# Attention scores with the two heads on the row halves of TensorE, in another order of blocks

## The diff under test

The keys of both heads stand together in one tile `kT` of 128 rows, and each head's product uses 64 of them, keys and queries; the zeroed halves and ScalarE's copy of keys are gone, and VectorE copies all 128 rows. The blocks are taken in the order 0 5 1 6 2 7 3 4, a wide one (0 to 3) and a narrow one in turn. A wide block has head 0 in `pair[0]` and head 1 in `pair[1]`; a narrow one has both in `pair[3]`, and its signs and its test for zero are one instruction for both heads. TensorE signals once for both heads, and waits for both tiles of the block two before. Both halves of a projection come in one go, behind the second and the fourth block. Behind the sixth and the eighth block, the third and fourth narrow one, two matmuls write `pair[2]` that nobody reads. The block whose signs VectorE takes straight from PSUM is block 7 alone, where it was one head of block 0 and one of block 7.

```diff
--- before.py
+++ after.py
@@ -67,24 +67,26 @@
 INPUT_AT, FIRST_VALUES_AT = 8, 12
 BLOCKS = 2 * SB
 
-QUERY_AT, QUERY_TAKEN_AT, KEY_AT, KEY_TAKEN_AT = (3, 4), 3, (7, 8), 8
-SIGNED = [n for n in range(BLOCKS) if n not in (0, 15)]
+ORDER = (0, 5, 1, 6, 2, 7, 3, 4)
+WIDE = SB // 2
+UNSIGNED = 7
+PROJECT_AT, QUERY_TAKEN_AT, KEY_TAKEN_AT = (1, 3), 3, 8
+WARM_AT = (5, 7)
 SCORE_CREDIT = 5
 MASK_SLOTS = 4
 
 
-def score_slot(n):
-
-    if n < SB:
-        return (0, 1, 3)[n % 3], 0
-    return (3, 0, 1)[(n - SB) // 2 % 3], n % 2 * 512
-
-
-def slot_before(n):
-
-    if n < SB:
-        return n - 3 if n >= 3 else (-5, -3, -1)[n]
-    return n - 6 if n >= SB + 6 else SB - 3 + (n - SB) // 2
+def score_slot(i, h):
+
+    return (h, 0) if i < WIDE else (3, h * 512)
+
+
+def signs_before(v, h=0):
+
+    return sum(2 if i < WIDE else 1 for i in ORDER[:v] if i != UNSIGNED) + h
+
+
+SIGNS = signs_before(SB)
 
 
 def build(nc, x, wq, wk, wvd, wvu, fq, fb, k1, k2, w_up, w_down, out):
@@ -125,7 +127,7 @@
         wqk = sb("wqk", [P, 2, NC, P], where=first)
         qT = sb("qT", [P, 2, S], where=first)
 
-        kz = gates[:, :, :].rearrange("p f t -> p (f t)")[:, 0:4 * S].rearrange("p (o h s) -> p o h s", o=2, h=2)
+        kT = gates[:, :, :].rearrange("p f t -> p (f t)")[:, 0:2 * S].rearrange("p (o s) -> p o s", o=2)
         on_diag = sb("on_diag", [P, MASK_SLOTS, P], where=first)
         sign = sb("sign", [P, MASK_SLOTS, S], BF16, where=first)
         masked = sb("masked", [P, MASK_SLOTS, S], where=first)
@@ -198,8 +200,7 @@
         wdT_ready = sem("wdT_ready")
         proj_ready = sem("proj_ready")
         q_taken = sem("q_taken")
-        k_taken = [sem(f"k_taken{h}") for h in range(2)]
-        keys_zeroed = sem("keys_zeroed")
+        k_taken = sem("k_taken")
         signs_ready = sem("signs_ready")
         scores_ready = sem("scores_ready")
         masked_ready = sem("masked_ready")
@@ -371,44 +372,44 @@
                 act.wait_ge(proj_ready, it * 2 + 1)
                 nc.scalar.mul(qT[:, odd, :], pair[2][:, :], -float(D) ** -0.5).then_inc(q_taken, 1)
 
-            def take_keys(it, odd):
-                act.wait_ge(proj_ready, it * 2 + 2)
-                act.wait_ge(keys_zeroed, 1)
-                nc.scalar.copy(kz[D:P, odd, 1, :], pair[2][D:P, :]).then_inc(k_taken[1], 1)
-
             def attend(p, last):
                 for b in range(B):
                     it, odd = p * B + b, b % 2
 
                     def signs(n):
-                        if n not in SIGNED:
+                        v, h = n // 2, n % 2
+                        i = ORDER[v]
+                        w = S - i * P
+                        if i == UNSIGNED or (i >= WIDE and h):
                             return
-                        w = S - n // 2 * P
-                        act.wait_ge(scores_ready, it * BLOCKS + n + 1)
-
-                        act.wait_ge(masked_ready, it * BLOCKS + n - 3 + SCORE_CREDIT)
-                        k, c = score_slot(n)
-                        nc.scalar.activation(sign[:, n % MASK_SLOTS, 0:w], pair[k][:, c:c + w], ACT.Sign).then_inc(signs_ready, 1)
-
+                        act.wait_ge(scores_ready, it * SB + v + 1)
+
+                        act.wait_ge(masked_ready, it * BLOCKS + n - 3 + (i >= WIDE) + SCORE_CREDIT)
+                        if i < WIDE:
+                            k, c = score_slot(i, h)
+                            nc.scalar.activation(sign[:, n % MASK_SLOTS, 0:w], pair[k][:, c:c + w], ACT.Sign
+                                                 ).then_inc(signs_ready, 1)
+                        else:
+                            nc.scalar.activation(sign[:, n % MASK_SLOTS:n % MASK_SLOTS + 2, 0:w],
+                                                 pair[3][:, :].rearrange("p (h c) -> p h c", h=2)[:, :, 0:w], ACT.Sign
+                                                 ).then_inc(signs_ready, 1)
 
                     act.wait_ge(stats_kept[odd], (p * (B // 2) + b // 2) * 3)
                     signs(0)
                     for n in range(BLOCKS):
-                        i, h = n // 2, n % 2
+                        i, h = ORDER[n // 2], n % 2
                         w = S - i * P
-                        signs(n + 1)
+                        if n + 1 < BLOCKS:
+                            signs(n + 1)
                         act.wait_ge(masked_ready, it * BLOCKS + n + 1 + SCORE_CREDIT)
                         nc.scalar.activation(masked[:, n % MASK_SLOTS, 0:w], masked[:, n % MASK_SLOTS, 0:w], ACT.Exp,
                                              bias=low_now[:, odd, i, h:h + 1], scale=-1.0,
                                              accum_out=sum_now[:, odd, i, h:h + 1]).then_inc(exp_done, 1)
                         if n == QUERY_TAKEN_AT and not (last and b == B - 1):
                             take_queries(it + 1, 1 - odd)
-                        if n == KEY_TAKEN_AT and not (last and b == B - 1):
-                            take_keys(it + 1, 1 - odd)
 
             act.sem_inc(exp_done, MASK_SLOTS)
             take_queries(0, 0)
-            take_keys(0, 0)
             with act.Fori(0, PAIRS - 1) as p:
                 attend(p, False)
             attend(PAIRS - 1, True)
@@ -549,7 +550,7 @@
             dve.wait_ge(xnT_ready, NT // 4)
             def take_keys(it, odd):
                 dve.wait_ge(proj_ready, it * 2 + 2)
-                nc.vector.tensor_copy(kz[0:D, odd, 0, :], pair[2][0:D, :]).then_inc(k_taken[0], 1)
+                nc.vector.tensor_copy(kT[:, odd, :], pair[2][:, :]).then_inc(k_taken, 1)
 
             def keep_diagonal(n, odd):
 
@@ -557,7 +558,7 @@
                 nc.vector.tensor_tensor_reduce(
                     out=on_diag[:, n % MASK_SLOTS, :], in0=masked[:, n % MASK_SLOTS, 0:P], in1=ident[:, :],
                     scale=1.0, scalar=0.0, op0=ALU.mult, op1=ALU.add,
-                    accum_out=diag_now[:, odd, n // 2, n % 2:n % 2 + 1]).then_inc(diag_done, 1)
+                    accum_out=diag_now[:, odd, ORDER[n // 2], n % 2:n % 2 + 1]).then_inc(diag_done, 1)
 
             def attend(p, last):
                 for b in range(B):
@@ -565,26 +566,38 @@
 
                     dve.wait_ge(stats_kept[odd], (p * (B // 2) + b // 2) * 3)
                     for n in range(BLOCKS):
-                        i, h = n // 2, n % 2
+                        v, h = n // 2, n % 2
+                        i = ORDER[v]
                         w = S - i * P
                         at = it * BLOCKS + n
 
-                        dve.wait_ge(exp_done, at + 1)
-                        k, c = score_slot(n)
-                        zeros = sign[:, n % MASK_SLOTS, 0:w]
-                        if n in SIGNED:
-                            dve.wait_ge(signs_ready, it * len(SIGNED) + SIGNED.index(n) + 1)
-                            nc.vector.tensor_scalar(zeros, zeros, 0.0, BIG, ALU.is_equal, ALU.mult)
+                        k, c = score_slot(i, h)
+                        slot = n % MASK_SLOTS
+                        if b == 0 and n in (0, 1, 2):
+                            dve.wait_ge(exp_done, at + (1, 1, 2)[n])
+                        if i < WIDE:
+                            dve.wait_ge(signs_ready, it * SIGNS + signs_before(v, h) + 1)
+                            nc.vector.tensor_scalar(sign[:, slot, 0:w], sign[:, slot, 0:w], 0.0, BIG, ALU.is_equal, ALU.mult)
+                        elif h == 0 and i != UNSIGNED:
+                            dve.wait_ge(signs_ready, it * SIGNS + signs_before(v) + 1)
+                            nc.vector.tensor_scalar(sign[:, slot:slot + 2, 0:w], sign[:, slot:slot + 2, 0:w], 0.0, BIG,
+                                                    ALU.is_equal, ALU.mult)
+                        elif h == 0:
+                            dve.wait_ge(scores_ready, it * SB + v + 1)
+                            nc.vector.tensor_scalar(sign[:, slot:slot + 2, 0:w],
+                                                    pair[3][:, :].rearrange("p (h c) -> p h c", h=2)[:, :, 0:w], 0.0, BIG,
+                                                    ALU.is_equal, ALU.mult)
+                        if n >= MASK_SLOTS or b > 0:
+                            dve.wait_ge(exp_done, at + 1)
+                            if n >= MASK_SLOTS:
+                                keep_diagonal(n - MASK_SLOTS, odd)
+                            else:
+                                keep_diagonal(n - MASK_SLOTS + BLOCKS, 1 - odd)
+                            dve.drain()
                         else:
-                            dve.wait_ge(scores_ready, at + 1)
-                            nc.vector.tensor_scalar(zeros, pair[k][:, c:c + w], 0.0, BIG, ALU.is_equal, ALU.mult)
-                        if n >= MASK_SLOTS:
-                            keep_diagonal(n - MASK_SLOTS, odd)
-                        elif b > 0:
-                            keep_diagonal(n - MASK_SLOTS + BLOCKS, 1 - odd)
-                        dve.drain()
```

(55 more changed lines are left out.)

## What the kernel has to compute

```python
def _L0_attn_ref(inputs, WQ, WK, WV_down, WV_up):      # 16 heads of 64, S = 1024, E = 256, batch 4
    Q = jnp.einsum('bse,ned->nbsd', inputs, WQ)
    K = jnp.einsum('bse,ned->nbsd', inputs, WK)
    scores = jnp.einsum('nbsd,nbSd->nbsS', K, Q) / jnp.sqrt(jnp.float32(d))
    scores = jnp.triu(scores)
    scores = jnp.where(scores == 0, jnp.finfo(jnp.float32).min, scores)
    attn = jax.nn.softmax(scores, axis=-1)
    inp_down = jnp.einsum('bse,ned->nbsd', inputs, WV_down)
    v_down = jnp.einsum('nbss,nbsd->nbsd', attn, inp_down)   # only the diagonal of attn is used
    V = jnp.einsum('nbsd,nde->nbse', v_down, WV_up)
    return inputs + jnp.mean(V, axis=0)

xn = _layernorm(x, axis=-1)
s = _L0_attn_ref(xn, L0_attn_WQ, L0_attn_WK, L0_attn_WV_down, L0_attn_WV_up)
g = _silu(_L0_ffn_ref(xn, ...))      # 16,384 experts chosen by product keys, top 10 of each of 8 query heads
return x + s * g
```

## Where the time went without the edit

| | before |
|---|---|
| median of 3 runs | 2960.52 us |
| lowest, highest | 2954.39, 2960.85 us |
| the profiled execution | 2960.49 us, span 2958.7 us |
| TensorE busy, whole span | 2439.5 us, 82% |
| VectorE busy | 2492.0 us, 84% |
| ScalarE busy | 1385.2 us, 47% |
| GpSimd busy | 246.0 us, 8% |
| mean granted TensorE clock | 0.923 |

### Its profile

The page is one execution under the profiler, slowest core; times in us unless marked ns, Lnnn a source line. Parts: engine busy times, 40 slices in busy tenths (PEclk is TensorE's granted clock), DMA queues, the critical chain, the costliest instruction groups (busy, mean ns, idle before and its releaser), DMA issues.

```text
span 2958.7 us, 54135 instructions
## 1 busy us (share of the span) xinstructions
PE 2439.5 (82%) x16608; PEld 1700.5 (57%) x16608; DVE 2492.0 (84%) x10934; ACT 1385.2 (47%) x2359; POOL 246.0 (8%) x254
## 2 busy tenths in 40 slices
PE   5989889899989338888888888888888888888879
PEld 3444444344444237666676776666667767666667
DVE  4777778778777799999899999998999999989982
ACT  3878778788788322332423423324234133232331
POOL 0000000000000011010110110101101101011010
PEclk9999999999999759889898998898989988989979
DMA  5000000000010000000000000000000000000000
GB/s 153 5 1 4 1 5 4 1 4 4 1 61 1 4 1 1 9 8 2 9 1 9 9 2 9 8 2 9 1 9 9 2 9 8 2 9 2 7 8 4
DMA packets 36414, 29.65 MB, mean 10 GB/s; under 512 B 22256, under 2 KB 35568, under 8 KB 35824
## 3 DMA queue, kind: packets, MB, share of 16 engines
q1 hardware_dynamic: 36080, 25.73, 2.8%
HBM read 21.53 MB, written 4.19 MB: 9 GB/s over the span
## 4 chain that ended last, share of the span: by engine, by line
PE 43%; DVE 40%; issue 8%; ACT 4%; DVEq 3%; DMA 1%; SPq 0%; ACTq 0%; POOL 0%; POOLq 0%
PE pair L891 11%; PE pair L970 8%; PE pair L872 8%; PE pair L982 7%; DVE hot_p L751 6%; DVE hot_w L755 5%; DVE sc L643 3%; DVE best_at L647 3%; DVE chunks L804 3%; PE pair L1016 3%; DVE best_at L641 2%; DVE hot_f L749 2%; DVE best L645 2%; PE pair L957 2%; DVEq L585 2%
## 5 line engine op out<-in xcount | busy, mean ns | idle before, releaser
L891 PE MATMUL pair<-qT,gates 128*128 128x512 f32 (+3 forms) x1536 | 612.7, 526 | 103.6 <-DVE low_now L586 102.0
L982 PE MATMUL pair<-wup_sb,chunks 128*128 128x256 f32 x2048 | 511.4, 394 | 130.7 <-DVE chunks L804 95.6
L458 ACT ACTIVATE chunks<-pair 128x512 f32<-128x512 f32 x256 | 153.1, 598 | 965.8 <-PE pair L970 965.6
L982 PEld LDWEIGHTS pair<-wup_sb,chunks 128*128 128x128 f32 x2048 | 389.0, 195 | 242.6 <-DVE chunks L804 131.3
L970 PE MATMUL pair<-xnT,wdT 128*128 (+1 forms) x2048 | 489.0, 382 | 0.0
L891 PEld LDWEIGHTS pair<-qT,gates 128*128 128x128 f32 x1536 | 252.4, 196 | 357.0 <-issue 191.5
L586 DVE CUSTOM_DVE_ANT_0 masked<-pair,sign 128x512 f32<-128x512 f32 (+7 forms) x512 | 388.3, 758 | 67.4 <-issue 0.5
L401 ACT ACTIVATE masked<-masked,low_now 128x512 f32<-128x512 f32 (+7 forms) x512 | 396.0, 773 | 82.5 <-DVE low_now L586 69.8
L970 PEld LDWEIGHTS pair<-xnT,wdT 128*128 128x128 f32 x2048 | 386.7, 191 | 66.3 <-issue 17.7
L444 ACT ACTIVATE gates<-pair 128x512 f32<-128x512 f32 x256 | 270.8, 1058 | 267.6 <-PE pair L957 267.3
L957 PE MATMUL pair<-hot_w,hot_p 80*128 80x32 f16 x8192 | 253.5, 181 | 165.2 <-DVE hot_w L755 164.4
(11 more groups left out here) (115 smaller groups left out, 2817.3 us busy)
## 6 DMA issues: line engine op xcount, KB each, us to landing
gates<-in_L_attn_inputs_dram SPq DMA_DIRECT2D x4, 1024.0 KB, 9.5
wup_sb<-in_L_ffn_W_down_dram SPq DMA_DIRECT2D x1, 4096.0 KB, 18.5
wup_sb<-in_L_ffn_W_up_dram SPq DMA_DIRECT2D x1, 4096.0 KB, 12.3
x_in<-in_L_attn_inputs_dram SPq DMA_DIRECT2D x16, 256.0 KB, 2.8
out_dram<-y SPq DMA_DIRECT2D x16, 256.0 KB, 2.2
wvu_sb<-in_L_attn_WV_up_dram SPq DMA_DIRECT2D x1, 1024.0 KB, 18.9
wvd_sb<-in_L_attn_WV_down_dram SPq DMA_DIRECT2D x2, 512.0 KB, 18.9
wqk<-in_L_attn_WQ_dram SPq DMA_DIRECT2D x16, 64.0 KB, 2.2
```

The costliest lines, as they stand in the source:

```text
L891: last = nc.tensor.matmul(pair[k][:, c + at:c + at + m], kz[:, odd, h, i * P:(i + 1) * P], qT[:, odd, i * P + at:i * P + at + m], start=Tr ...
L982: last = nc.tensor.matmul(pair[3][:, j * 512:j * 512 + E], gated[:, s % 2, f % UNIT, j * P:(j + 1) * P], wup_sb[:, f, :], start=(f == 0), ...
```

## On the chip

Run time went up by 3.7%.

| | before | after |
|---|---|---|
| median | 2959.38 us (4 runs) | 3067.73 us (4 runs) |
| lowest, highest | 2954.39, 2960.85 us | 3065.83, 3068.92 us |
| ratio | | 1.0369, 95% interval 1.0351 to 1.0387 |

What follows compares the result with a forecast made beforehand. The prediction took ScalarE, about 23.2 us of work a round, as the next limit after TensorE; with waits a round takes 26 to 26.5 us, 2.7 us less, times 32 rounds 86 us, giving 2,872 us, range 2,805 to 2,955.

Steps and rivals of the forecast that it cites:

- TensorE is the busiest engine of the stage and the row halves cut its 15.5 us of products a round to about 8: Attention stage: TensorE 88% busy, 25.6 us a round; both heads' 64-row products stream side by side, 15.5 us becoming about 8.
- ScalarE keeps 23.2 us and VectorE 20.8 us of work a round: Attention stage: ScalarE falls from 23.9 to about 23.2 us a round, VectorE from 22.1 to about 20.8, 22.5 with drains.
- The next limit is ScalarE, and a round takes 26 to 26.5 us: Attention stage: ScalarE limits next, not full; a round takes 26 to 26.5 us with each head pair's turn, 2.7 us less.
- the wait of a wide block for both tiles of the one before: Attention stage: only a narrow block lies between wide ones, so ScalarE won't be full; counted within 26 to 26.5 us a round.
- The unread matmuls cost 3.4 us of streaming, and TensorE streams 4 us a round less than before: Attention stage: unread matmuls bring back 4 x 0.86 = 3.4 us; TensorE streams some 19 us a round with triangles, 4 less.
- The projections move without cost: Attention stage: projections counted as 6.9 us of TensorE streaming a round, with no wait named for their new place.
- A rival in the prediction: Attention stage: TensorE, idle between bursts, falls to 1.2 GHz for half of each round; some 3,020 us; slower given 0.16.

## Afterwards

### Why the prediction was wrong

**The main cause.** The stage is a ring in which masking frees a place in PSUM and then products, sign, zero test and the next masking follow, and the change put more work one behind the other in this ring than the faster products took out of it: a round took 32.5 us where it had taken 29.1. Two heads stream side by side on the row halves only if both are given to TensorE together. So the products of a wide block (one of the four widest) start when both tiles of the wide block before are masked, and the kernel signals once for both, so that no sign starts before the products of both heads are done. In the same queue stand the projections in one go and the unread matmuls, each with a wait of its own.

The sizes come from building the change up in steps. The kernel before took 2,957 us beside these runs. With the new order, layout, merged signs and projections in one go, but keys zero-padded to 128 rows and each head waiting and signalling for itself, it took 2,971. With the unread matmuls added it took 3,041, with both heads given together (one wait and one signal) 3,228, and with the row halves added 3,068, which is the changed kernel. So giving the heads together cost 187 us and the row halves gave 160 back, 27 lost on balance; the unread matmuls cost 70 and the rest 14. The three middle kernels were run once each, and steps of 70 us and more are well above the spread of repeated runs of one kernel, at most 27 us here; the first step, 14 us, is not. The sizes also hold only in this sequence: in the changed kernel itself, taking the unread matmuls away made it about 20 us slower, and giving each head for itself left it 11 us slower, since either edit also touches what the row halves or the clock need. The one edit that clearly gained there was copying the queries two tiles earlier, 50 of the 108 us.

Which part of giving the heads together costs was not run separately. The trace with zero-padded keys points at the signal: there TensorE waited 11.6 us in 592 for masked tiles, and ScalarE 138.0 us for the last matmul of a block.

**Point by point.**

- *TensorE is the busiest engine of the stage and the row halves cut its 15.5 us of products a round to about 8.* The halving held. Both heads of a 1024-wide block took 1.99 us together, as long as one head's 1.98 us when they were sent singly. The Trainium skill, "TensorE: Matmul & The Clock Gate", Part 3, says that matmuls on distinct row groups run concurrently; the trace agrees.
- *ScalarE keeps 23.2 us and VectorE 20.8 us of work a round.* This held too: 104.13 / 148 x 32.5 = 22.9 and 94.24 / 148 x 32.5 = 20.7 us.
- *The next limit is ScalarE, and a round takes 26 to 26.5 us.* This is the step that failed. The prediction named the wait of a wide block for both tiles of the one before, and gave it, with the turn of each head pair, about 3 us on top of ScalarE's work; a round took 32.5 us, 9.6 above that work. It took the time from the busiest engine's work, and the ring of waits set it. For a 768-wide block the way from the masking of the wide block before, through the products and the sign to the start of the zero test, took 3.7 us, and the narrow block kept VectorE busy for 1.7 of them. The first 1.0 us of the 3.7 was the end of the key projection, so in that block the joint wait held nothing up. VectorE's waits for signs and scores rose from 4.3 to 9.3 us a round.
- *The unread matmuls cost 3.4 us of streaming, and TensorE streams 4 us a round less than before.* Measured by busy time both missed. The unread matmuls kept TensorE busy for 5.6 us a round (101.3 us in 18.2 rounds), and its whole busy time fell by 0.8 us only, from 25.7 (130.63 / 148 x 29.1) to 24.9 (113.40 / 148 x 32.5). Nor was their place looked at. The first pair waits for VectorE's key copy, in the middle of a wide block. TensorE stood idle 3.1 us before it in the mean round; in the lines below it then ran the pair at the lower clock and came late to the next wide block.
- *The projections move without cost.* The sum had their streaming and no term for their waits. The key projection waits for ScalarE's copy of the queries and stands ahead of a wide block. With that copy made two tiles earlier, and nothing else changed, the kernel took 3,018 us, 50 less: nearly half of the loss went with this one placement.
- *A rival in the prediction: the clock falls to 1.2 GHz for half of each round, some 3,020 us.* The time was 48 us short, and the clock did fall, but only from 0.94 to 0.98 of full before to 0.90 to 0.93, far from half of the time at the lower level. The way of 3.7 us told above is one whose products ran at the full clock, so waits are there without it. How much of the 108 us is the clock was not separated.

The timeline of the changed kernel around the first unread pair (L890), which runs at the lower clock (a granted 0.72 over 512 to 518 us), and the 640-wide block behind it:

```profile
511.13 1.22 DVE L553 COPY gates<-pair 128x1024 f32<-128x1024 f32 x1
512.40 3.25 PE L890 MATMUL pair<-qT,gates 128*128 128x512 f32 x4 [3.10 <-DVE gates L553]
513.84 0.08 DVE L599 DVE_READ_ACCUMULATOR2_ANT low_now<- 128x1 f32 x1
515.59 1.73 PE L907 MATMUL pair<-qT,gates 64*128 64x512 f32 x8
518.31 0.33 DVE L580 TENSOR_SCALAR sign<-sign 128x640 bf16<-128x640 bf16 x1 [2.59 <-ACT sign L390]
```

The tile it needs is masked by 513.92, but the products start at 515.59, behind the unread pair, and VectorE idles 2.59 us. Without the unread matmuls the wait ahead of the 640-wide tiles fell from 56.8 to 35.8 us in 592, and yet the kernel took 3,088 us, with the clock fallen to between 0.84 and 0.89.

### What to carry to other kernels

An engine that is relieved gives time only if the work it feeds can start earlier. Before adding up busy times, follow one item through the ring of buffers and see what the other engines have to do while it passes. Two half-array products side by side are begun together and signalled together here, and in a ring with few places this can cost more (187 us, measured with full-row products) than the faster products give (160 us). Where products are long, a signal for each tile is the first thing to try. Work that is put between two blocks on an in-order engine, unread or useful, brings its own waits along, so look at what it waits for before placing it ahead of the block that others wait for.

### What the hardware showed that was not expected

- With 64-row products sent one after the other, TensorE was busy 98 to 99% of the stage and its granted clock was 0.71 to 0.85; with 128-row products, zero-padded (the new order without unread matmuls, each head for itself), it was busy 84 to 88% and the clock was 0.98 to 1.00. On the rows shown, being busy was not enough to hold 2.4 GHz when half the rows were used. That this is due to the rows is read from the comparison, and was not isolated from the pauses at each change of tile shape. The Trainium skill, "TensorE: Matmul & The Clock Gate", Part 1, has the clock follow how busy the engine has been; the traces of 128-row products do not speak against it; these do, unless the pauses inside the busy time count as idle.
- Going from a 64-row product to the 128-row triangle and back took time. A 512-wide product with its triangle took 1.22 us, against 0.91 where both use 128 rows, and the triangle's weight load waited 1.50 us at the lower clock, for the whole product. The Trainium skill, "TensorEngine Tiling (Array Packing)", Key Properties, says that a change of tiling mode drains the engine; this trace agrees, with 0.31 us for the way there and back. It shows in the changed kernel too: a 768-wide block of two heads took 1.71 us from its first product to the next block's (506.89 to 508.60), where 1.5 x 0.86 us of streaming and two triangles (0.05 us each in the kernel before) make 1.4, an estimate. Eight blocks a round make that up to some 2.5 us, for which the prediction had no term.
